# Decay rows and masks loaded after the inputs, row loads of the next quad spread over 20 units

**Profile.** The page is one execution under the profiler, slowest core; times in us unless marked ns, Lnnn a source line. Parts: engine busy times, 40 slices in busy tenths (PEclk is TensorE's granted clock), DMA queues, the critical chain, the costliest instruction groups (busy, mean ns, idle before and its releaser), DMA issues.

```text
span 729.5 us, 17257 instructions
## 1 busy us (share of the span) xinstructions
PE 696.8 (96%) x5911; PEld 446.9 (61%) x5914; DVE 526.0 (72%) x1130; ACT 495.7 (68%) x1019; POOL 214.2 (29%) x300
## 2 busy tenths in 40 slices
PE   5899999999999999999999999999889999999976
PEld 2555545555555565556556555655349998999864
DVE  2444776999999898999988998997224554444298
ACT  1566453477878787877788787778776666666374
POOL 5000000126123333333332332200025756666300
PEclk8999999899999999999999999999999999999998
DMA  9799957306745865675577558520168777855297
GB/s 183 227 271 297 364 180 198 130 14 114 138 114 115 182 138 136 153 186 131 127 172 153 143 127 179 128 43 18 47 152 219 278 204 212 237 182 183 98 400 253
DMA packets 77206, 124.44 MB, mean 171 GB/s; under 512 B 14184, under 2 KB 47464, under 8 KB 77000
## 3 DMA queue, kind: packets, MB, share of 16 engines
q1 hardware_dynamic: 68368, 98.32, 52.2%
q0 software_dynamic: 8752, 25.02, 11.4%
HBM read 72.56 MB, written 49.72 MB: 168 GB/s over the span
## 4 chain that ended last, share of the span: by engine, by line
PE 85%; DVE 6%; DMA 5%; issue 1%; ACT 1%; SPq 1%; POOL 0%; DVEq 0%; POOLq 0%; ACTq 0%
PE ps L1521 20%; PE ps L1454 14%; PE ps L1505 13%; PE ps L1609 8%; PE ps L1631 8%; PE ps L1402 7%; PE ps L1443 7%; PE ps L1409 4%; DMA arena<-in_x 2%; PE ps L1592 2%; DVE mxa L1059 2%; DVE arena L1363 1%; DVE x_room L1368 1%; DVE arena L1353 1%; PE ps L1394 1%
## 5 line engine op out<-in xcount | busy, mean ns | idle before, releaser
L1059 DVE TENSOR_REDUCE mxa<-ps 128x1 f32<-128x512 f32 (+3 forms) x608 | 358.5, 653 | 47.4 <-PE ps L1443 27.9
L930 ACT ACTIVATE arena<-ps 128x512 f32<-128x512 f32 x576 | 303.6, 604 | 83.9 <-PE ps L1505 43.8
L1454 PE MATMUL ps<-aug 57*128 57x512 f32 (+3 forms) x768 | 217.8, 401 | 2.5 <-DVE mxa L1059 0.4
L1505 PE MATMUL ps<-aug 59*128 59x512 f32 (+3 forms) x768 | 216.1, 399 | 0.5 <-ACT arena L930 0.5
L1521 PE MATMUL ps<-arena,v_q 128*32 128x512 f32 (+3 forms) x1536 | 155.5, 500 | 6.7 <-ACT arena L930 6.3
L1505 PEld LDWEIGHTS ps<-aug 59*128 59x128 f32 x768 | 109.6, 185 | 76.9 <-ACT arena L930 69.0
L1454 PEld LDWEIGHTS ps<-aug 57*128 57x128 f32 x768 | 109.3, 186 | 47.5 <-DVE mxa L1059 30.8
L851 POOL DMA_INDIRECT y_dram<-arena,y_row_of x71 | 69.4, 977 | 51.2 <-DVE y_row_of L1292 43.9
L1443 PE MATMUL ps<-key_mask,key_rows 64*128 64x64 bf16 (+2 forms) x704 | 79.0, 208 | 0.0
L834 POOL DMA_INDIRECT xs_dram<-arena,slot x64 | 62.8, 981 | 52.7 <-ACT arena L930 36.4
L1609 PE MATMUL ps<-arena 128*128 128x128 f32 x568 | 75.2, 275 | 0.0
(11 more groups left out here) (143 smaller groups left out, 663.2 us busy)
## 6 DMA issues: line engine op xcount, KB each, us to landing
aug<-k_parts SPq DMA_DIRECT2D x96, 128.0 KB
aug<-q_parts SPq DMA_DIRECT2D x96, 128.0 KB
arena<-xs_dram SPq DMA_DIRECT2D x71, 128.5 KB, 2.6
k_parts<-arena SPq DMA_DIRECT2D x16, 512.0 KB, 5.3
q_parts<-arena SPq DMA_DIRECT2D x16, 512.0 KB, 5.0
arena<-y_dram SPq DMA_DIRECT2D x16, 512.0 KB, 6.8
xn_dram<-arena SPq DMA_DIRECT2D x8, 512.0 KB, 7.9
a_dram<-arena SPq DMA_DIRECT2D x128, 32.0 KB
```

The lines of the kernel that those rows point to most:

```text
L930: nc.scalar.activation(prob_slot(q, i), score_bank(q, i), ACT.Exp).then_inc(exp_done, 1)
L1059: nc.vector.tensor_reduce(dst, src, AX.X, ALU.max).then_inc(piece_used, 1)
L1454: ins = nc.tensor.matmul(banks[:, at_ * width:(at_ + 1) * width], k_aug[n][rows, hp, ib * P:(ib + 1) * P], q_aug[n][rows, hp, lo:lo + widt ...
L1505: ins = nc.tensor.matmul(out_[:, col0:col0 + hi - lo], q_aug[n][rows, h // SIDES_OF_ARRAY, jb * P:(jb + 1) * P], k_aug[n][rows, h // SIDES ...
```

**Timings so far.**

| | before |
|---|---|
| time, median of 3 (range) | 735.6 us (730.46 to 740.89) |
| profiled execution, its span | 731.33 us, 729.5 us |
| granted clock, mean | 0.986 |
| TensorE busy | 696.8 us (96%) |
| VectorE, ScalarE, GpSimd busy | 526.0, 495.7, 214.2 us |
| chain that ended last: PE, DVE, DMA | 85%, 6%, 5% |
| 0 to 20 us: PE busy, DMA share, GB/s | 12.15 us, 0.88, 179 |
| 20 to 60 us: the same | 37.39 us, 0.87, 257 |
| 250 to 450 us: PE, DVE busy, DMA share | 198.87, 182.26 us, 0.64 |
| decay rows: 6 loads of 72 KB, 6 of 88 KB | 7.6 and 8.0 us to landing |

**Reference program.**

```python
xn = layernorm(x)
Q, K, V = proj(q_w, q_b), proj(k_w, k_b), proj(v_w, v_b)    # 16 heads of 16, of xn
S = einsum('hid,hjd->hij', K, Q) * HEAD_DIM ** -0.5
delta = idx[:, None] - idx[None, :]
S = where(delta < 0, -inf, S) - delta
s = (softmax(S) @ V) @ o_w.T + o_b
# mixture on xn: top 2 of 8 experts by softmax(xn @ gate_w)
h = gelu(einsum('th,ehi->eti', xn, fc1_w) + fc1_b)
y = einsum('eti,eih->eth', h, fc2_w) + fc2_b
out = x + s * silu(einsum('eth,te->th', y, combine))
```

**Modification.** The eight small mask loads move from ahead of the first chunk to after its late constants. The decay rows, loaded by GpSimd's queue at the start, wait until both chunks of the first batch are normalised (`DECAYS_AFTER`), behind the setting of ones. In the windows the row loads are released at 0, 1, 3, 5, 7, 8, 10, 12, 14, 15, 17 and 19 units done (before: 0 to 11, one a unit); the store of the last quad's second half follows the fifth load (before: the ninth), and the store of this quad's first half follows the tenth (before: the twelfth). `AHEAD`, the number of pieces of a quad that are computed a window early, falls from 14 to 10, which moves the quad's first piece and the maxima's transpose four items back in the window.

```diff
-AHEAD = 14
+AHEAD = 10
 AHEAD_OF_MAXIMA = 4
-PACE = 2
-STORE_BESIDE = 8
+STEPS_OF_LOADS = [7 * g // 4 for g in range(12)]
+STORE_BESIDE = (9, 4)
+DECAYS_AFTER = 2
@@ SyncE
-            sp.wait_ge(masks_clear, 2)
-            for side in range(SIDES_OF_ARRAY):
-                (four loads: key_mask, query_mask, key_rows, query_rows)
                         for name in LATE_CONSTS:
                             sp.dma_start(*loads[name]).then_inc(consts_in, 16)
+                        load_masks()
             def window(q, n):
                 for g in range(NLOAD):
                     if 0 < q < NQ - 2:
-                        sp.wait_ge(s_done, NU * q + 1 + PACE * g // 2)
+                        sp.wait_ge(s_done, NU * q + 1 + STEPS_OF_LOADS[g])
                         load_rows(q + 2, (n + 2) % AUG, g)
-                    if g == STORE_BESIDE and q > 0:
+                    if g == STORE_BESIDE[1] and q > 0:
                         store_half(q - 1, 1)
-                store_half(q, 0)
+                    if g == STORE_BESIDE[0]:
+                        store_half(q, 0)
                 if q + 1 < NQ:
                     load_maxima(q + 1, (n + 1) % AUG)
@@ GpSimd
+            for n in range(AUG):
+                nc.gpsimd.memset(v_q[n][:, :, :, HD:2 * HD], 1.0).then_inc(ones_set, 1)
+
+            pool.wait_ge(xn_ready, DECAYS_AFTER)
             for n in range(AUG):
                 for side in range(SIDES_OF_ARRAY):
                     (loads of k_rows and q_rows into k_aug[n], q_aug[n])
-            for n in range(AUG):
-                nc.gpsimd.memset(v_q[n][:, :, :, HD:2 * HD], 1.0).then_inc(ones_set, 1)
```

More of the change, by code:

```diff
@@ L478, in _, with load_masks @@
                 sp.sem_inc(xn_out[c], 16)
+            def load_masks():
+                sp.wait_ge(masks_clear, 2)
+                for side in range(SIDES_OF_ARRAY):
+                    rows = slice(ROW_TILE * side + 1, ROW_TILE * (side + 1))
+                    sp.dma_start(key_mask[rows, :], mask_neg[0:HALF_P - 1, 0:HALF_P]).then_inc(consts_in, 16)
+                    sp.dma_start(query_mask[rows, :], mask_negT[1:HALF_P, 0:HALF_P]).then_inc(consts_in, 16)
+                    sp.dma_start(key_rows[rows, HALF_P:P], ident_b[0:HALF_P - 1, 0:HALF_P]).then_inc(consts_in, 16)
+                    sp.dma_start(query_rows[rows, HALF_P:P], ident_b[1:HALF_P, 0:HALF_P]).then_inc(consts_in, 16)
             def load_x_chunk(b, c):
```

**Forecast.** It took the quads as bound by TensorE's order of work, busy 198.87 of 200 us. A gain of 3 us at the start against a loss of 2.6 us in the quads summed to about zero: 735 us, 722 to 750.

**Effect.** Run time went up by 3.3%.

The changed kernel takes 760.7 us in the median of ten runs (752.8 to 769.9), the kernel before 734.1 us beside it. The ratio is 1.033, with a 95% interval from 1.028 to 1.038: slower by about 25 us. Two of the ten runs, 769.5 and 769.9 us at a lower granted clock than the rest, count as slow and stand outside the ratio. The profiled execution took 753.2 us with a span of 751.4 us, at a mean granted clock of 0.985 (before 0.986).

A forecast was written before the change was run, and what follows sets the result against it.

The forecast's parts named there:

- The opening: Start of the kernel: without the decay loads the second input chunk comes up to 5 us earlier, 3 us counted as kept.
- The path: Start, 5.45 to 20.51 us: the chain is the second input chunk's load; VectorE's statistics and TensorE's work follow it.
- the strongest case for the other side: In the quads: row loads land at 7.7 us, TensorE waits 3 us in each of 13, 770 us; slower: 0.17.
- The maxima: End of each quad: maxima about 2 us later, loads take 2.4 us to issue, no slack before the next quad.
- both deadlines: In the quads: rows for the first piece and maxima for the next quad; 0.2 us a quad, 2.6 us over 13.

**Why the prediction was wrong.**

The prediction was no change, 735 us within 722 to 750; the kernel went to 760.7 us. The main cause is a part of the change that the title does not name: the step from fourteen to ten pieces computed ahead (a piece is a block of scores whose maxima VectorE takes). With the row loads released one a unit and the stores at their old places, the kernel took 758.5 us at ten pieces and 731.7 us at fourteen, all else equal: 26.8 us, the whole loss. The other parts of the change together are worth a few microseconds.

**The opening: right in size, in part by luck.** I counted 3 us gained from loading decay rows and masks later. With that part alone the kernel took 731.7 us against 734.2, a gain of 0.45%. The path was only half as I told it. The input chunk left the chain altogether, and so did TensorE's wait of 5.5 us for its weights; its first projection came 4.3 us earlier and the next ones about 9 us earlier. Then TensorE stood 4.9 us for the mask loads, now issued behind the late constants, and ran at a granted clock of 0.50 (1.2 GHz) until 42 us. The same change made the gain and took most of it back; I had not counted the wait for the masks.

**Row loads, the strongest case for the other side: the time was near (770 us) by luck, the reason wrong.** I had the last row load issued 13.8 us after the first one of the quad with a landing of 4.2 to 7.7 us, and so no slack, or 3 us of waiting. It was issued 14.0 us after the first. But the landing figures belonged to other loads: that line of the profile counts only the loads whose landing is known, here the decay rows of the crowded opening. Where TensorE did wait for row loads, they landed in 3.2 to 4.0 us. Spreading the loads and moving the stores changed nothing clear of the noise at ten pieces ahead (758.5 us without, 760.7 us with). At fourteen pieces the same spread and stores cost 68 us more (799.7 against 731.7), so ten pieces are what made the spread bearable; the price of that room was higher than anything the spread brought.

**The maxima: the step that failed.** I saw that the maxima come about 2 us later (2.2 measured, from the start of the quad) and that their load then ends near the start of the next quad, and I counted 0.2 us a quad for both deadlines, of rows and of maxima. It measured about 1.8 us a quad (26.8 us over 15 quads). Two things were missing. First, the load: from the start of the transpose to the landing takes 6.3 us in one quad of the changed kernel (1.6 us until VectorE, busy with four reductions, has copied the result, 1.8 us for three issues, 2.8 us from the fourth issue to its landing), and only six instead of ten pieces are left to work on meanwhile. With the wait for it taken away the kernel took 744.9 us, so it is worth about 12.5 us. It does not come in every quad: at ten pieces with early loads, eight of fifteen quads took 26.1 to 26.3 us and six 27.0 to 31.5. Second, I took TensorE to be the only limit in the quads since it was busy 198.87 of 200 us, and so put VectorE at nothing without asking how near it was: it was busy 182.26 of the same 200 us. Four pieces fewer computed ahead means that VectorE has 32 reductions to do between the start of a quad and its maxima where it had 28, at 0.62 us each when they run without a pause. TensorE may run only four pieces ahead of them, since there are four banks for pieces; the table of how many pieces follow each unit was left as it was. In the kernel without the wait for the load, VectorE's reductions hold 28% of the chain of waits in the quads, against 1.7% in the kernel before, and a quad takes 26.0 us, against 25.0 to 25.4 in those read. With reductions over half the columns, and so 38% shorter, the step from fourteen to ten cost 1.2% instead of 3.8%: by these ratios some 19 of 28 us hang on VectorE's rate, part of the wait for the load among them.

The Trainium skill, in "Perfetto Trace Analysis", section "Optimization Strategy", says that the same gap repeating on the engine that should be saturated can mean too few buffers for the next tile. The trace agrees as far as it goes: a gap that repeats is TensorE's wait for a bank that VectorE has not yet read, 5.1 us in 15 waits of its matmuls in the changed kernel, against one of 0.4 us in the kernel before, with the same four banks. More banks were not tried.

**What stays open.** About 8 us stay between ten and fourteen pieces when VectorE's reductions are made faster; whether they come from the order of items on TensorE and ScalarE, or from the later place of the maxima, was not settled. Eighteen pieces ahead took 769.1 us, but with 9.7 us of waits for rows in it, so it does not tell whether any shift against the table of pieces per unit costs. A table made anew for ten pieces was not tried.

**What to carry to other kernels.**

How far ahead work is computed is a slack that several engines live on: before cutting it, count for each one what it must do between the start of a stage and the result that the next stage waits for, and compare that with the engine's idle time there (in a quad of the kernel before VectorE idled 1.8 us between the first unit, at 264.1 us, and the last reduction ahead of the maxima, and the four reductions moved into this stretch take 2.5). An idle weight load in front of a late-looking DMA is not yet a wait of TensorE; look for the same gap in a run without the late DMA. A figure of landing times holds for the loads that it counts.

**What the runs showed of the hardware.**

Waits of TensorE cost more than their length. With the spread loads, the moved stores and fourteen pieces ahead its matmuls waited 30.6 us for rows, but the kernel took 68 us more than with early loads and old stores. This is that kernel from 200 to 260 us (busy time and instructions of each engine, then the granted clock, the DMA share and GB/s):

```profile
200.00:260.00 60.00, 55.68 (x513) 31.80 (x513) 43.84 (x84) 37.84 (x71) 13.47 (x19) 0.83 0.49 112
```
The granted clock was 0.83 there and 0.89 to 0.94 in the rest of the quads from 260 us on, where the kernel before has 1.00 from 250 to 450 us; the product matmuls over 512 columns took 675 ns in the mean, against 619 ns with fourteen pieces and early loads. Between the two levels of 1.2 and 2.4 GHz these are means over stretches that fell to the lower one for a part, behind waits of 1.8 to 3.7 us. Behind a wait of 2.1 us that ended at 271.8 us the granted clock was 0.50 from 274 to 276 us and 1.00 again from 278 us; behind one of 1.8 us that ended at 362.4 us it stayed at 1.00. How the 37 us beyond the waits themselves divide is not shown.

A reduction over 512 columns of PSUM took 680 ns and one over 256, every second, 419 ns: half the columns save 38%, not half. Without a pause they follow one another faster than that: eight over 512 columns took 4.93 us, 0.62 us each. The Trainium skill gives 120 cycles and one for each column at 0.96 GHz in "VectorE: DVE Perf Modes", section "The TRN2 errata — SBUF-src ops pay a fixed extra latency per instruction"; an estimate from it, 658 and 392 ns, is within 7% of both.
